# A two-layer graph network on one core: the last two blocks of the attention reordered, the aggregation opened in rounds of six blocks

## What was changed

On SP, the load of part 0 moves from slot (15, 0) to slot (14, 1), behind the low transpose of unit 59, and the wait for the masks goes to part 1. Part 1 stays in its place (its slot is now (15, 1), behind the low transpose of unit 63). The load of the x1 rows goes ahead of store_hidden(14). On PE, the turning of block 14 goes between the high and the low product of unit 63. The opening now takes all four groups over six blocks, then over blocks 6 to 11, then 12 and 13, then 14 and 15. On ACT, all four casts go ahead of hidden_high(1). On DVE, hidden_low(0) and degree(0) go ahead of norm1(14), hidden_low(1) and hidden_low(2) behind norm1(15), and degree(1) and degree(2) behind hidden(15).

```diff
--- before.py
+++ after.py
@@ -344,12 +344,12 @@
                     load_adj(ib + 2, parity)
                 if h == 3 and not final(ib):
                     transpose_mask(ib + 1)
-                if final(ib) and h == 0:
+                if isinstance(ib, int) and ib == NB - 2 and h == 1:
                     sp.wait_ge(probs_lo_ready, UNITS - 4)
+                    load_hidden(0)
+                if final(ib) and h == 1:
+                    sp.wait_ge(probs_lo_ready, UNITS)
                     sp.wait_ge(mask_in, 16 * NB)
-                    load_hidden(0)
-                if final(ib) and h == 2:
-                    sp.wait_ge(probs_lo_ready, UNITS)
                     load_hidden(1)
 
             sp.wait_ge(sd_ready, 1)
@@ -379,10 +379,10 @@
             block_loop(sp, body)
 
             load_hidden(2)
-            store_hidden(NB - 2)
             sp.wait_ge(unit_multiplied, UNITS - 3)
             sp.wait_ge(x1_stored, 16 * (NB - 2))
             sp.dma_start(X1R[:, 0:CH - 1, :, :], paired(x1_dram)[:, 0:CH - 1, :, :]).then_inc(x1_in[0], 16)
+            store_hidden(NB - 2)
             store_x1(NB - 1)
             store_hidden(NB - 1)
             load_hidden(3)
@@ -575,9 +575,9 @@
                 if final(ib) and h == 2:
                     hidden_high(0)
                     cast(0, 0, 0)
-                    hidden_high(1)
                 if final(ib) and h == 3:
                     cast(0, 1, 1)
+                    h1_relu(ib - 1)
 
 
             def cast(c, t, j):
@@ -640,10 +640,10 @@
                     slot(ib, h, parity)
             block_loop(act, body)
 
-            h1_relu(NB - 2)
             cast(1, 0, 2)
+            cast(1, 1, 3)
+            hidden_high(1)
             hidden_high(2)
-            cast(1, 1, 3)
             h1_relu(NB - 1)
             hidden_high(3)
 
@@ -829,8 +829,10 @@
                 multiply(u, k, ib, h, parity)
                 if h == 1 and past(ib, 2):
                     hidden(ib - 2)
+                if final(ib) and h == 3:
+                    transpose_h1(ib - 1)
                 multiply_low(k, h, parity)
-                if h == 3 and past(ib, 1):
+                if h == 3 and past(ib, 1) and not final(ib):
                     transpose_h1(ib - 1)
 
             for g in range(GROUPS):
@@ -862,17 +864,20 @@
                     last.then_inc(out_summed, 1)
 
             split = [2 * hi for lo, hi in PARTS]
+            pe.wait_ge(hid_lo_ready, 1)
+            aggregate(0, 0, 0, split[0])
+            hidden(NB - 2)
+            for j in range(1, BUFS):
+                aggregate(j, j, 0, split[0])
+            transpose_h1(NB - 1)
             pe.wait_ge(hid_lo_ready, 2)
-            aggregate(0, 0, 0, split[1])
-            hidden(NB - 2)
-            aggregate(1, 1, 0, split[1])
-            transpose_h1(NB - 1)
+            aggregate(0, 0, split[0], split[1])
+            hidden(NB - 1)
+            for j in range(1, BUFS):
+                aggregate(j, j, split[0], split[1])
             pe.wait_ge(hid_lo_ready, 3)
-            aggregate(0, 0, split[1], split[2])
-            aggregate(1, 1, split[1], split[2])
-            aggregate(2, 2, 0, split[2])
-            hidden(NB - 1)
-            aggregate(3, 3, 0, split[2])
+            for j in range(BUFS):
+                aggregate(j, j, split[1], split[2])
             pe.wait_ge(hid_lo_ready, 4)
             for j in range(BUFS):
                 aggregate(j, j, split[2], NB)
@@ -1080,13 +1085,9 @@
                     norm1(ib - 1)
                 if h == 2 and not final(ib):
                     mask_rows(ib + 1, 1 - parity)
-                if final(ib) and h == 2:
+                if final(ib) and h == 1:
                     hidden_low(0)
                     degree(0)
-                    hidden_low(1)
-                if final(ib) and h == 3:
-                    degree(1)
-                    degree(2)
 
             def degree(q):
                 if isinstance(q, int) and q == 0:
@@ -1146,12 +1147,15 @@
                     slot(ib, h, parity)
             block_loop(vec, body)
 
-            hidden(NB - 2)
-            hidden_low(2)
             x1_sum(NB - 1, 1)
             x1_stats(NB - 1)
+            hidden(NB - 2)
             norm1(NB - 1)
+            hidden_low(1)
+            hidden_low(2)
             hidden(NB - 1)
+            degree(1)
+            degree(2)
             hidden_low(3)
```

## The computation

```python
# layer 0: attention with 4 heads
h = relu(layernorm(x))
ht = (h @ W).reshape(N, 4, 256).transpose(1, 0, 2)
e = leaky_relu(src[:, :, None] + dst[:, None, :], 0.01) + adj[None]
att = softmax(e, axis=-1)
x = x + einsum('hij,hjd->hid', att, ht).mean(axis=0)
# layer 1: mean over neighbours
A = (adj != 0)
hidden = relu(layernorm(x)) @ W1 + b1
deg = A.sum(axis=0)
x = x + A @ hidden / deg[:, None]
```

## Baseline

| | |
|---|---|
| median of 3 runs | 596.38 us (595.22 to 596.96) |
| the profiled execution, its own time | 597.32 us |
| its span | 595.5 us |
| busy in the span: PE, DVE, ACT, POOL | 527.2, 455.1, 453.7, 33.2 us |
| mean granted clock of TensorE | 0.967 |
| last product of the attention ends | 518.2 us |
| last round of the opening starts | 541.5 us |
| the loop of the aggregation starts and ends | 544.9 and 590.9 us |

### Its profile

The page is one execution under the profiler, slowest core; times in us unless marked ns, Lnnn a source line. Parts: engine busy times, 40 slices in busy tenths (PEclk is TensorE's granted clock), DMA queues, the critical chain, the costliest instruction groups (busy, mean ns, idle before and its releaser), DMA issues.

```text
span 595.5 us, 8989 instructions
## 1 busy us (share of the span) xinstructions
PE 527.2 (89%) x2992; PEld 308.9 (52%) x2992; DVE 455.1 (76%) x586; ACT 453.7 (76%) x379; POOL 33.2 (6%) x64
## 2 busy tenths in 40 slices
PE   7998889989797989798989899798989899687996
PEld 7843335545454545363545455454545455365885
DVE  6577968897786888687889798788888894455883
ACT  3377959998979697887898789979889892436660
POOL 3100000000000000000000000000000001001111
PEclk8799999999999999898999899999999999897999
DMA  8028518999999999999999999999999999741111
GB/s 307 3 100 273 106 36 183 223 219 212 225 196 226 194 200 210 212 185 234 201 233 220 210 236 198 228 209 229 204 231 216 216 203 185 212 141 63 45 44 35
DMA packets 300263, 108.76 MB, mean 183 GB/s; under 512 B 284720, under 2 KB 295360, under 8 KB 297680
## 3 DMA queue, kind: packets, MB, share of 16 engines
q1 hardware_dynamic: 300208, 108.45, 85.1%
q10 hardware_dynamic: 32, 0.01, 0.0%
HBM read 30.81 MB, written 6.32 MB: 62 GB/s over the span
## 4 chain that ended last, share of the span: by engine, by line
SPq 36%; PE 20%; DMA 12%; ACT 11%; DVE 10%; issue 10%; POOLq 0%; POOL 0%; DVEq 0%; ACTq 0%
SPq L305 15%; SPq L313 13%; DMA probs_hi_t<-probs_hi 9%; PE ps_relu L859 9%; PE ps_q L796 4%; ACT logits L548 3%; DVE probs_lo L1019 3%; ACT probs_hi L556 3%; SPq L323 2%; PE ps_q L772 2%; SPq L275 1%; DMA hidden_in<-hidden_scratch 1%; ACT ps_relu L540 1%; SPq L297 1%; DMA x<-in_x 1%
## 5 line engine op out<-in xcount | busy, mean ns | idle before, releaser
L796 PE MATMUL ps_q<-h_w_split,probs_hi_t 128*128 128x512 f16 x1024 | 250.9, 390 | 43.5 <-DMA probs_hi_t<-probs_hi 41.9
L796 PEld LDWEIGHTS ps_q<-h_w_split,probs_hi_t 128*128 128x128 f16 x1024 | 94.9, 100 | 162.2 <-issue 37.2
L540 ACT ACTIVATE ps_relu<-dst_rows,src_bias 128x2048 f32<-128x2048 f32 x63 | 124.0, 1968 | 56.9 <-DVE small L1010 56.7
L1010 DVE CUSTOM_DVE_ANT_0 logits<-ps_relu,adj_rows 128x2048 f32<-128x2048 f32 x48 | 110.0, 2291 | 46.8 <-PE ps_relu L782 44.9
L805 PE MATMUL ps_q<-h_w_split,probs_lo_t 128*128 128x256 f16 x1024 | 122.3, 273 | 0.7 <-DMA probs_lo_t<-probs_lo 0.6
L1019 DVE SCALAR_TENSOR_TENSOR probs_lo<-logits,small,probs_hi 128x2048 f16<-128x2048 f32 x48 | 112.7, 2349 | 6.0 <-ACT probs_hi L556 6.0
L805 PEld LDWEIGHTS ps_q<-h_w_split,probs_lo_t 128*128 128x128 f16 x1024 | 99.9, 98 | 25.5 <-DMA probs_lo_t<-probs_lo 2.7
L556 ACT ACTIVATE probs_hi<-logits,small 128x2048 f16<-128x2048 f32 x48 | 95.4, 1988 | 0.1
L548 ACT ACTIVATE logits<-logits,small 128x2048 f32<-128x2048 f32 x48 | 95.4, 1988 | 0.0
L859 PE MATMUL ps_relu<-hidden_split,mask_columns 128*128 128x512 f32 x256 | 62.8, 406 | 6.3 <-DVE hidden_split L1108 5.6
L859 PEld LDWEIGHTS ps_relu<-hidden_split,mask_columns 128*128 128x128 f32 x256 | 49.6, 195 | 18.2 <-DVE hidden_split L1108 6.3
(11 more groups left out here) (89 smaller groups left out, 322.5 us busy)
## 6 DMA issues: line engine op xcount, KB each, us to landing
adj_rows<-in_adj SPq DMA_DIRECT2D x16, 1024.0 KB, 6.3
dst_rows<-dst_scratch SPq DMA_DIRECT2D x4, 1024.0 KB, 5.6
x_all<-in_x SPq DMA_DIRECT2D x4, 512.0 KB, 6.8
x<-in_x SPq DMA_DIRECT2D x16, 128.0 KB, 2.5
x_scratch<-x SPq DMA_DIRECT2D x16, 128.0 KB, 2.0
hidden_scratch<-hidden SPq DMA_DIRECT2D x16, 128.0 KB, 2.2
out<-out_rows SPq DMA_DIRECT2D x16, 128.0 KB, 1.7
x_in<-x_scratch SPq DMA_DIRECT2D x1, 1792.0 KB, 8.3
```

The costliest lines, as they stand in the source:

```text
L540: nc.scalar.activation(R[:, :], rows, ACT.Relu, scale=(1.0 - SLOPE) / SLOPE, bias=src[:, bass.ds(u, 1)]).then_inc(relu_ready, 1)
L796: last = nc.tensor.matmul(ACC[parity][:, :], TA[:, e, b, :], H[:, h, b, :], start=(h == 0 and b == 0), stop=False)
L1010: nc.vector.tensor_tensor_reduce(out=logits_of(h, parity), in0=R[:, :], in1=ADJ[:, parity, :], scale=-1.0, scalar=3.0e38, op0=ALU.add, op1 ...
```

## Measured

Run time went down by 1.0%.

**590.77 us** (median of eight) against 596.67 (595.22 to 598.28) on the same chip: ratio 0.990, 95% interval 0.9874 to 0.9925. One of the eight executions of the changed kernel was disturbed, took 1049.95 us and is left out of the ratio; the other seven lie between 588.56 and 593.8, with a median of 590.44. So it is faster by 5.9 us where 8.5 were forecast, inside the range. The profiled execution took 591.1 us for a span of 589.3.

The account below looks back on a forecast made before the run. Bounds: DMA nearly full in the attention's last stretch, nothing full from 518.1 to 541.5, PE full from 549.4. Gains of 5.9 us to the last round and 2.6 in the loop make 8.5: 587.9 us, range 585.5 to 594.5.

Parts of the forecast that it names:

- The term of 2.6 us in the loop: Loop's 192 matmuls at full clock: 43.5 us instead of 46.08, a gain of 2.6 us.
- (a): First load of hidden rows moved to block 14: stall and clock fall only move, attention ends at 517.9, 0 us gained.
- rival 2: SP's queue stays late: last transposes 3.5 us late even without the load ahead; only -2.5 us, 593.9 us; chance 0.12.
- the wait of 3.5 us in block 14: PE's products in block 14 start at 493.7 instead of 490.23, very likely bringing half clock for 1.7 us.
- (b): Block 14's turning between the last products: costs PE 0.3 us there, gives nothing.
- (c): Opening in rounds of six: PE has 24 matmuls and hidden(14) without waiting for the second part, until 524.3.
- (d): x1 rows loaded ahead of store_hidden(14): load lands at 522.5 to 525.8, taken 524.2; store at 524.6, before 529.30.
- (e): From norm1(15) to the loop: last round at 535.6 instead of 541.52; degrees 1 and 2 fit with 0.2 us spare.
- (f): The loop: shorter idle time ahead keeps PE's clock full; 43.5 us instead of 46.08, ending at 582.45.
- Rival 1: PE's clock falls again in the tail, after waits of 2.3 and 1.6 us; price 2.6 us, 590.5 us; chance 0.25.
- 3: Rival: PE held at half clock between 494 and 582; slower from about 23 us more than forecast; chance 0.06.
- 4: Rival: nothing comes of the change; queue stays late plus one more half-clock stretch, 596 us; chance 0.07.

Follow-up runs that it names:

- e10: The kernel before the change, run and traced again unchanged; 596.75 us.
- e5: The kernel before, with only the first load of hidden rows moved to block 14; ratio 1.0017, 598.98 us against 597.26.
- e8: The kernel before, with only DVE's order changed at the end (x1_sum(15), x1_stats(15) ahead of hidden(14), degrees 1 and 2 behind hidden(15)); ratio 0.9972, 597.03 us.
- e11: e6 with the first load of hidden rows back in block 15 and norm1(14) ahead of hidden_low(0) on DVE; ratio to before 0.984, 588.66 us.
- e2: The changed kernel with the first load of hidden rows back in block 15; ratio to before 0.9954, 594.6 us.
- e9: The changed kernel, run and traced again unchanged; ratio to before 0.9894, 592.97 us.
- e1: The changed kernel with the load of the x1 rows back behind store_hidden(14); ratio to before 0.9846, 588.3 us.
- e6: The changed kernel with the x1 rows in two loads, 768 KB ahead of store_hidden(14) and 1024 KB behind it; ratio to before 0.9832, 588.62 us.
- e7: e1 with degree(3) and degree(4) also pulled ahead of the last low half on DVE; ratio to before 0.9917, 592.58 us.
- e12: e6 again, on the chip of e9 and e11; ratio to before 0.9844, 589.29 us.
- e4: The changed kernel with block 14's turning back behind the last low product; ratio to before 0.9899, 591.5 us.
- e3: The changed kernel without both moves on SP's queue (first load of hidden rows, load of x1 rows); ratio to before 0.9863, 589.25 us.

## Review

### Why the prediction held, and where it was off

**The sum, step by step, in the profiled execution.** Taken 1.68 us later throughout, the forecast's marks are met: norm1(15) at 525.0 against 524.6 to 525.05; last round 535.9 against 535.6; loop 539.2 against 538.95 and 43.81 us against 43.5. Tail: -7.9 us against -8.5.

That the tail agrees so well is in part luck with the trace of before. The term of 2.6 us in the loop is the price of a fall in that one trace, in which the part behind the last round took 54.0 us. In e10 and e5 it took 52.2 and 52.1, in e8 51.8, against 51.7 to 51.8 in the changed kernel. In e10 a fall in the opening, ahead of the round, took its place (12 matmuls in 5.49 us, not 3.02), and so both tails of before come to 114.5.

(a) Held in its result, wrong inside. From the store of hidden(12) to the end of the last low product it is 35.9 us, against 37.2 before (a fall in it) and 35.5 in e10 (none); e5 prices the move at nothing, and so does e11, with norm1(14) first. In the order as changed it is not nothing: without it (e2) the kernel is 3.2 us slower, for the reason given there, which (a) does not have. The fall that (a) called very likely didn't come in this trace, and the attention ended at 516.9, as the prediction had it for that case, not at 517.9. The step "the last high transpose then issues in 2 us" failed: it took 4.09 with no load ahead. So rival 2's premise was true, and its conclusion not: PE waited 1.01 and 0.69 us for the transposes of unit 62, which are issued ahead of that one, and not at all for the late one. And the wait of 3.5 us in block 14 was 1.40 here, since PE itself came to it 1.5 us later against the store of hidden(12) than in the trace of before (492.74 less 1.68, before 489.59). In the seven other runs with the load in block 14 it was 2.42 to 4.14, with a fall in e9, e1, e5, e6 and e7 and none in e12 (2.66) and e4 (3.11).

(b) Held: e4. (c) Held: the rounds waited for nothing, and 24 matmuls with hidden(14) took 6.6 us, forecast 6.4. (d) The landing lay inside its bounds, and near the value taken; that the order as such was a loss of 1 us next to the other order (e1) I had said only in half a sentence ("later than with nothing ahead of it"), without asking what the forward move gives back. (e) Held: degrees 1 and 2 fit under the store and the load, with 0.25 us to spare.

**(f) is the step that was off, as a chance.** The loop ran at full clock, as forecast. The fall, which I put at one in four, came in the opening in one of the two profiled executions, and by the two lots of times in about half of all; that share is argued. Rival 1 named the place and read it rightly as one gap with a turning inside, but made it too short: 2.6 us from the end of the 24 matmuls to the second round (524.3 to 526.9), 2.3 of them waiting, less than the 2.49 us at which the clock had held. It is 3.8 us here (524.98 to 528.80) and 3.5 in e9 (525.49 to 529.01), with 0.44 us of turning in it. Against the store of hidden(12) PE came to it 1.0 us earlier than forecast (0.5 in e9), and the low half of part two, behind norm1(15) on DVE, let it go on 0.2 us later (0.4). At such a length the prediction's own rows had a fall (3.59 us), yet it remains a chance: in the trace of the changed kernel a wait of 3.65 us (248.88) brought none. The fall's price there is 1.7 to 2.2 us (e9, e2, e4); I had taken 2.6. In half of the executions that is 1 us on the mean; with the 0.6 us of the tail it would turn 8.5 into 6.9. The last microsecond to the 5.9 measured is within the interval (4.5 to 7.5 us) and is not explained further.

The Trainium skill (page "TensorE: Matmul & The Clock Gate", section "The HAM clock gate") says that the same kernel measures 6, 11 or 14 matmuls at half clock, depending on the phase of the gate when the kernel starts. These runs show such a difference from execution to execution in the middle of a kernel: nearly the same two waits, with the clock at 1.00 behind them in one (six matmuls in 1.65 us) and 0.57 in the other.

**The rivals.** 1 is true in one of two profiled executions, and by the times in about half of all. 2: the late transpose is real, its cost isn't. 3 never came near: the longest stretches at half clock in these tails were in e4 (between 525 and 533) and e7 (535 to 542), some 7 us each. 4: excluded by the interval. What the gain was made of: about 1.4 us the DVE order (e8), most of the rest the rounds of six with ACT's order, which take PE off the second part's landing (from e8 to e3, not tried alone); nothing the turning; minus 1 us by the chain the x1 rows; and the early load nothing by itself, but without it the order as changed loses 3.2 us (e2).

### What to carry to other kernels

Size a gap on PE by both of its ends, across short pieces of work inside it: a stage that ends earlier than forecast makes the gap behind it longer. A gap has a chance of a fall and a place, not a fixed price. Try an early load in the old order and in the new: what is worth nothing in one can be needed in the other. Before a large load is moved ahead of a small store on one queue, split it: 768 KB ahead and 1024 KB behind kept what both orders give. Align two traces on an instruction ahead of the change before reading differences of a few us.

### What was not expected of the hardware

- The same instructions reach the store of hidden(12) between 480.2 and 483.8 us in 14 profiled executions. The number of groups of 8 high products that took over 2.2 us instead of 1.90 doesn't order them: 4 in the earliest (e4, 480.21) and 9 to 14 in most of the late ones, but 12 in e7 at 480.88 and 6 in e12 at 483.08.
- The high transpose of unit 63 took 2.84 to 4.09 us to issue with no load right ahead of it, in the eight traces with the first load in block 14 (4.09 at 506.80 here). The trace of before has one of 2.07 us with no load ahead, in block 14.
- PE's waits of 2.4 to 3.1 us in blocks 14 and 15 brought a fall in some traces (2.42 in e9, 2.47 in e11) and none in others (2.42 in e2, 2.47 in e3 and e10, 3.11 in e4); those of 3.9 us or more brought one each time (e1, e5, e6, e7).
- A 128 KB store behind the x1 rows' load took 4.6 to 5.4 us to land (4.8 here), 1.9 with nothing ahead or with 768 KB ahead; the load itself took 10.0 us on a full queue, 8.3 on an emptier one.
- A fall of the clock cost less than 1 us under a wait (e7) and 1.7 to 2.2 in the opening (e9, e2, e4).
